# Squares of a query folded to 64 partitions, so that one pass of matmuls subtracts high and low parts

**Profile.** One profiled execution on the slowest core, in us unless ns is written; L12 is line 12 of the kernel. 1 busy time (PEld: TensorE's weight loads), 2 busy tenths in 40 slices (PEclk: granted clock), 3 DMA queues, 4 the chain that ended last, 5 costly groups with the idle time before them and its releaser, 6 DMA issues. The chain is left out here.

```text
span 713.1 us, 13034 instructions
## 1 busy us (share of the span) xinstructions
PE 665.2 (93%) x4766; PEld 638.0 (89%) x4766; DVE 474.1 (66%) x978; ACT 379.0 (53%) x647; POOL 224.8 (32%) x207
## 2 busy tenths in 40 slices
PE   5999999699789999779999999999999999998996
PEld 4999999699679998779999999999989778987996
DVE  7999998999476565756566566566446433657654
ACT  6976775963355656446555565565313231353461
POOL 1021040001043336234565465365203042123420
PEclk9999999899999999999999999999999999999999
DMA  4000002000162200031011011110017000022101
GB/s 139 15 1 1 2 1 72 0 2 1 38 209 80 74 0 1 2 114 37 29 52 52 29 52 40 41 52 29 2 64 205 11 9 0 2 89 83 51 1 36
DMA packets 32267, 30.65 MB, mean 43 GB/s; under 512 B 5057, under 2 KB 30328, under 8 KB 32227
## 3 DMA queue, kind: packets, MB, share of 16 engines
q1 hardware_dynamic: 32227, 30.13, 14.1%
HBM read 29.47 MB, written 0.65 MB: 42 GB/s over the span
## 5 line engine op out<-in xcount | busy, mean ns | idle before, releaser
L769 PE MATMUL g_fm<-count_src_space,count_dst_space 125*125 125x313 bf16 x640 | 111.1, 303 | 7.8 <-DVE count_src_space L472 6.2
L769 PEld LDWEIGHTS g_fm<-count_src_space,count_dst_space 125*125 125x125 bf16 x640 | 87.7, 139 | 9.8 <-DVE count_src_space L472 6.7
L110 DVE TENSOR_TENSOR ffn_hid_lo<-ffn_hid,ffn_hid_hi 128x628 fp32r<-128x628 f32 x56 | 54.4, 977 | 55.7 <-ACT ffn_hid L1299 55.6
L469 DVE TENSOR_SCALAR count_dst_space<-count_node_no,count_dst_f 125x626 bf16<-125x626 f16 x160 | 53.8, 375 | 0.1
L769 PE MATMUL g_rt<-count_src_space,count_dst_space 125*125 125x313 bf16 x160 | 48.4, 303 | 0.0
L110 POOL TENSOR_TENSOR ffn_w_lo<-ffn_raw,ffn_w_hi 128x512 fp32r<-128x512 f32 x21 | 28.7, 1374 | 49.2 <-DVE ffn_w_hi L1143 49.2
L1299 ACT ACTIVATE ffn_hid_hi<-g_fm,g_affine 128x628 fp32r<-128x628 f32 x32 | 28.0, 876 | 28.5 <-PE g_fm L1363 24.8
L656 ACT ACTIVATE count_src_space<-count_away,count_field,count_neg_field 125x314 bf16<-125x314 f16 x75 | 42.0, 638 | 0.0
L110 POOL TENSOR_TENSOR heads_kT_lo<-heads_kT,heads_kT_hi 128x628 fp32r<-128x628 f32 x14 | 21.6, 1544 | 52.4 <-ACT heads_kT L1701 52.4
L110 POOL TENSOR_TENSOR g_w_lo<-first_head_raw,g_w_hi 128x512 fp32r<-128x512 f32 x18 | 25.8, 1437 | 34.2 <-ACT g_w_hi L1693 32.0
L180 POOL TENSOR_SCALAR g_rstd<-g_mv 125x1 f32<-125x1 f32 x15 | 5.0, 336 | 98.0 <-DVE g_mv L173 97.9
(11 more groups left out here) (448 smaller groups left out, 1964.6 us busy)
## 6 DMA issues: line engine op xcount, KB each, us to landing
first_w<-in_L_ffn_expert_w SPq DMA_DIRECT2D x9, 256.0 KB, 4.1
ffn_raw<-in_L_ffn_expert_w SPq DMA_DIRECT2D x9, 256.0 KB, 2.7
first_w<-in_L_ffn_W SPq DMA_DIRECT2D x8, 256.0 KB, 3.4
ffn_raw<-in_L_ffn_W SPq DMA_DIRECT2D x8, 256.0 KB, 2.7
first_head_raw<-in_L_mix_Wk SPq DMA_DIRECT2D x8, 256.0 KB, 2.8
first_head_raw<-in_L_mix_Wq SPq DMA_DIRECT2D x8, 256.0 KB
first_head_raw<-in_L_mix_Wv SPq DMA_DIRECT2D x8, 256.0 KB
first_head_raw<-in_L_mix_Wo SPq DMA_DIRECT2D x8, 256.0 KB, 3.4
```

Of the source, the lines that this page charges most:

```text
L110: return engine.tensor_tensor(lo[at], whole[at], hi[at].bitcast(F32), ALU.subtract)
L469: ins = nc.vector.tensor_scalar(hot_dst[:, i, :], node_no[:], dst_f[:, c:c + 1], None, ALU.is_equal)
L769: mm = nc.tensor.matmul(cnt[t][0:R, 0:LO], hot_dst[:, i, t * R:(t + 1) * R], hot_src[:, i, 0:LO], start=first, stop=last)
```

**Old kernel.**

- time before, median of 3: 713.85 us (713.75 to 715.86)
- profiled execution, its own time: 715.47 us
- its span in the profile: 713.1 us
- TensorE matmul busy: 665.2 us, 93%
- TensorE weight load busy (overlaps): 638.0 us, 89%
- VectorE busy: 474.1 us, 66%
- ScalarE busy: 379.0 us, 53%
- GpSimd busy: 224.8 us, 32%
- mean granted TensorE clock: 0.987

**Computes.**

```python
def _phi(x, proj):
    u = jnp.einsum('bshd,md->bshm', x, proj)
    sq = 0.5 * jnp.sum(jnp.square(x), axis=-1, keepdims=True)
    return jnp.exp(u - sq) * (1.0 / np.sqrt(M)) + EPS_ATT
scale = KD ** (-0.25)
q = (jnp.einsum('bsd,dhk->bshk', inputs, Wq) + bq) * scale
k = (jnp.einsum('bsd,dhk->bshk', inputs, Wk) + bk) * scale
v = jnp.einsum('bsd,dhk->bshk', inputs, Wv) + bv
phi_q = _phi(q, proj)
phi_k = _phi(k, proj)
kv = jnp.einsum('bshm,bshk->bhmk', phi_k, v)
z = jnp.einsum('bshm,bhm->bsh', phi_q, phi_k.sum(axis=1))
attn = jnp.einsum('bshm,bhmk->bshk', phi_q, kv) / z[..., None]
attn_out = jnp.einsum('bshk,hkd->bsd', attn, Wo) + bo
```

**Modification.** VectorE adds the upper 64 partitions of the summed squares to the lower 64, which leaves 64 partial sums per node. Their high part is put in the lower half of the partitions of one tile, their low part in the upper half, so one pass of two matmuls over 128 partitions takes both, where two passes of two stood. VectorE has one operation more (add, copy and subtract, each on 64 partitions, in place of copy and subtract on 128). In the loop `key_bias` of the next head is moved ahead of the query's `sum_squares`.

```diff
+    HALF = P // 2
...
-        q_sum, k_sum, q_sum_parts = a.sb("q_sum", [P, NF]), a.sb("k_sum", [P, NF]), a.parts("q_sum", [P, NF])
+        q_sum, k_sum, q_sum_split = a.sb("q_sum", [P, NF]), a.sb("k_sum", [P, NF]), a.sb("q_sum_split", [P, NF], F32R)
+        q_half = a.sb("q_half", [HALF, NF])
...
                 nc.vector.tensor_tensor(to[:], sq[:, 0], sq[:, 1], ALU.add).then_inc(summed, 1)
                 if what:
                     dve.wait_ge(summed, h * 2 + 2)
-                    nc.vector.tensor_copy(q_sum_parts[0][:], q_sum[:]).then_inc(q_sum_ready, 1)
-                    dve.wait_ge(q_sum_ready, h * 2 + 1)
-                    rest(nc.vector, q_sum_parts, q_sum).then_inc(q_sum_ready, 1)
+                    nc.vector.tensor_tensor(q_half[:], q_sum[0:HALF], q_sum[HALF:P], ALU.add).then_inc(q_sum_ready, 1)
+                    dve.wait_ge(q_sum_ready, h * 3 + 1)
+                    nc.vector.tensor_copy(q_sum_split[0:HALF], q_half[:]).then_inc(q_sum_ready, 1)
+                    dve.wait_ge(q_sum_ready, h * 3 + 2)
+                    nc.vector.tensor_tensor(q_sum_split[HALF:P], q_half[:], q_sum_split[0:HALF].bitcast(F32), ALU.subtract).then_inc(q_sum_ready, 1)
...
                 if not last:
+                    key_bias(h + 1)
                     sum_squares(h + 1, 1)
-                    key_bias(h + 1)
...
-                pe.wait_ge(q_sum_ready, h * 2 + 2)
-                for j in range(2):
-                    for to, at in both_halves(fm[f]):
-                        mm = nc.tensor.matmul(to, minus_all[:], q_sum_parts[j][:, at], start=False, stop=j == 1)
+                pe.wait_ge(q_sum_ready, h * 3 + 3)
+                for to, at in both_halves(fm[f]):
+                    mm = nc.tensor.matmul(to, minus_all[:], q_sum_split[:, at], start=False, stop=True)
                 mm.then_inc(fm_done, 1)
```

**Predicted.** The prediction took TensorE to set the pace in the heads: 4.35 us of saved passes, with 0.1 us taken off for leftovers, summed as 713.85 - 4.3 = 709.6 us, range 708.3 to 711.1.

**After the run.** The kernel now needs 0.51% more time.

The changed kernel takes 717.90 us (median of 9, 716.34 to 720.79) where the kernel before takes 713.85 us (median of 9, 712.69 to 717.40): a ratio of 1.0051, with a 95% interval of 1.0030 to 1.0071. It is slower by 2.1 to 5.1 us. The profiled execution took 716.65 us and spans 714.9 us, at a mean granted TensorE clock of 0.983.

The account below looks back on a forecast made before the run.

Parts of the forecast that it names:

- The saving on TensorE: In the heads, two of four matmuls on the squares go, 0.29 us, twice per head; 15 places count, 4.35 us.
- the high part of `phi_k`: Key's features in a head: done at 451.75 us, while TensorE now comes at 451.64 us, 0.11 us too early.
- The query's summed squares: VectorE's add, add, copy, subtract start about 446.4 us, end by 449.7; TensorE wants them at 451.35: off the path.
- The small copy to `sqk`: Moved ahead of the squares, it lets ScalarE's exponentials start earlier: 0.2 to 0.3 us, enough to cover the gap.
- The way to end slower that the prediction named: VectorE's longer chain, slowed by GpSimd, delays key's features 0.7 us in 7 heads: costs 4.9 us, giving 714.4 us.
- The chance of 0.90 for faster: Whole kernel: chance 0.90 of faster by over 0.3%, beside 0.08 within 0.3% and 0.02 slower by over 0.3%.

**Why the prediction was wrong.**

The prediction said 709.6 us, 0.6% faster than before; the kernel became 0.5% slower (ratio 1.0051, 1.0030 to 1.0071).

Times in a head are counted from its first key sum, the first of the ten small matmuls that sum the squares of the key.

**The main cause.** VectorE and GpSimd take turns on the operations that stand here, and the extra add on VectorE shifted the turns. GpSimd's subtract for the low part of the query now comes during that add and gets the next turn. VectorE's copy takes 1.70 us instead of 0.48, and its subtract, behind a second operation of GpSimd, 1.79 us instead of 0.81. VectorE comes to the key's features (`phi_k`) 1.06 us later in the head (6.53 against 5.47 us). It gets 0.33 us back because their high part is no longer held itself (0.83 us instead of 1.16), so their low part is ready 0.72 us later, and TensorE can't go on without it. With the extra add alone, copy and subtract on 128 partitions and all matmuls kept, the kernel took 718.01 us (ratio 1.0049), as much as the whole change.

The table shows it for all kernels. It gives, in us into the fifth head, when the low part of `phi_k` is ready on VectorE and when TensorE starts the product with `phi_k` for the second of the two feature blocks, which follows its pass on that low part; then the mean length of the second to the seventh head. The last column is of TensorE's passes on the query's summed squares. All are differences of starts (and one duration) in the timelines.

| kernel | low part ready | second block starts | head lasts | passes on the squares per block |
|---|---|---|---|---|
| before | 8.17 | 8.91 | 27.26 | 2 |
| only `key_bias` moved | 8.08 | 8.82 | 27.18 | 2 |
| only one pass left out | 8.17 | 8.91 | 26.95 | 1 |
| only the extra add (and the move) | 8.77 | 9.52 | 27.86 | 2 |
| changed | 8.89 | 9.64 | 27.71 | 1 |
| changed, query's low part after the squares | 9.10 | 9.84 | 27.89 | 1 |
| changed, weights' low part after `phi_k` | 7.90 | 8.65 | 26.70 | 1 |
| before, weights' low part after `phi_k` | 7.82 | 8.67 | 27.00 | 2 |

In seven of the eight the second block starts 0.74 or 0.75 us after the low part is ready (0.85 in the last, where TensorE no longer waits for `phi_k`), and the rest of the head takes 18.33 to 18.36 us with two passes and 18.04 to 18.07 us with one. So a head lasts as long as `phi_k` takes to come, plus a constant, less 0.29 us for the pass taken out of the second block.

Point by point:

- **The saving on TensorE, 0.29 us in each of 15 places, 4.35 us.** Right in price, but only half of the places count. In each head the saving of the first block lies ahead of the product that needs `phi_k`. With the pass left out and VectorE untouched, TensorE's weight load for the high part came 0.13 us earlier, right behind the end of that part, and then stood for 0.31 us ahead of the low part; the second block started 8.91 us into the head as before, and the head became 0.31 us shorter instead of 0.58. The prediction checked only the high part of `phi_k` against its use. In the kernel before the low part was ready at 453.28 us and used at 453.33, and TensorE's weight load stood for it in six of the heads, for 1.1 us in all. This step failed.
- **The query's summed squares, by four operations of VectorE of 0.81 us at most, would be ready 1.6 us early.** This is the step that turned the sign. The operations took 0.81, 0.81, 1.70 and 1.79 us. They ended at 452.87 us, 6.50 us into the head, TensorE's weight load stood 0.29 us for them, and the pass on the squares started 6.56 us into the head instead of 6.37. Behind them on VectorE the key's features came late. The row of the kernel before that warned of it was GpSimd's, which took 2.19 us for what takes 1.54 alone.
- **The small copy to `sqk`, which ScalarE needs for the key's exponentials, moved ahead, would bring `phi_k` 0.2 to 0.3 us earlier.** It brought the exponentials' end forward by 0.12 us (5.32 instead of 5.44 us into the head), but VectorE was not free to use it. Alone the move made the head 0.08 us shorter and the total no different (ratio 1.0003).
- **The way to end slower that the prediction named**, a delay of the key's features of 0.7 us in 7 heads, was the one that happened, with a delay of 0.72 us. It was priced at 714.4 us since all 4.35 us were set against it; slower by over 0.3% got a chance of 0.02. Seven times 0.73 us of later start, less eight times 0.29 us, is 2.8 us. From the first key sum to the first matmul of the stage behind the heads the changed kernel takes 229.28 us and the one before 226.53, 2.75 us more. The measured difference, 2.1 to 5.1 us by the ratio, holds it. The first head's wait for the high part of `phi_k` is not the same in every trace (3.3 to 4.7 us over the eight kernels), so a single total says less than the length of the later heads.
- **The chance of 0.90 for faster** rested on durations that were taken as fixed while the change moved their starts.

The fold itself does shorten the kernel once the turns suit it. With GpSimd's low part of the next head's weights, and what GpSimd does behind it, held until `phi_k` is written, the folded kernel takes 711.16 us (ratio 0.9952, 0.9931 to 0.9973) and a head 26.70 us; the kernel before with the same delay takes 714.05 us (0.9985) and a head 27.00 us. In both the second block starts at about the same time (8.65 and 8.67 us into the head), so even then it is the saving in the second block alone that is kept. In the eighth head of that folded run, where the delay does not apply, the subtract takes 1.79 us again instead of 0.81 and the low part of `phi_k` is ready at 8.89 us instead of 7.90.

That the copy and the subtract were held, and not slow for working on 64 partitions, also shows in the first head of the changed kernel, in which GpSimd is idle at that point:

```profile
305.88 0.81 DVE L1588 TENSOR_TENSOR heads_q_half<-heads_q_sum 64x628 f32<-64x628 f32 x1
...
306.72 0.48 DVE L1590 CAST heads_q_sum_split<-heads_q_half 64x628 fp32r<-64x628 f32 x1
...
307.24 0.81 DVE L1592 TENSOR_TENSOR heads_q_sum_split<-heads_q_half,heads_q_sum_split 64x628 fp32r<-64x628 f32 x1
```

The Trainium skill, in "SBUF — State Buffer", section "SBUF: two separate sides", says that VectorE and GpSimd share one pair of ports under an exclusive lock for a whole instruction, when VectorE's operation has two inputs in SBUF (against a GpSimd operation that reads SBUF) or runs in a mode with two ports. The trace of the changed kernel agrees: the copy asked for at 449.34 us ended at 451.04, 0.33 us after GpSimd's operation ended, where it takes 0.48 us alone.

Not tried: an order in which neither of GpSimd's operations meets VectorE's chain, and the extra add without the earlier copy to `sqk`.

**What to carry to other kernels.**

Where VectorE and GpSimd both work on SBUF, one more operation on VectorE can cost more than its own duration, as it shifts the later turns. So price each operation of the stretch once alone and once behind GpSimd's, and look for operations of either engine that last longer than their twins (2.19 against 1.54 us here). That the matmuls of the busiest engine show no wait doesn't mean slack: look at its weight load's waits as well (1.1 us here for the low part), and compare the end of every input, the low part as well as the high, with the start of its use before counting a saving ahead of it. When an operation in the way is found, see what comes into the gap: pushing the first of GpSimd's two operations back won nothing (718.60 us), pushing back the one that nobody needed yet made the folded kernel faster than the one before (711.16 us, ratio 0.9952).

**What the runs showed of the hardware.**

- In these traces the engine that asks while the other is at work gets the next turn, even ahead of an operation that follows at once on the other engine. In the changed kernel GpSimd asked 0.38 us into VectorE's add and worked 1.83 us (1.54 alone), and the copy behind the add took 1.70 us instead of 0.48. In the kernel before GpSimd asked 0.02 us after the subtract had started, and that subtract took its 0.81 us while GpSimd took 2.19. With only the small copy to `sqk` moved ahead of the query's sum, VectorE's chain came 0.17 us later, GpSimd asked during the copy instead, and the round turned: 1.55 us for GpSimd, 2.07 us for the subtract. The Trainium skill, in the same page's section "Who interferes with whom", says that the order of issue and not the shape decides who is blocked; the three cases agree.
- On VectorE an add or a subtract that is not held takes 0.81 us on 64 partitions and on 128 (628 columns, fp32), and the copy 0.48 and 0.49 us. The add of partitions 64 to 127 onto 0 to 63 costs no more than one within the same partitions.
